# Shared expert of a gated attention and MoE layer in units of four tiles, with its adds on VectorE

**Profile.** How to read it: one execution, slowest core, us unless ns; L and a number is a source line. 1 busy time by engine, 2 the same in 40 slices (tenths; PEclk the granted TensorE clock), 3 DMA queues, 4 the chain that set the end, 5 groups by cost and what they waited for, 6 DMA issues and landing times.

```text
span 239.4 us, 4751 instructions
## 1 busy us (share of the span) xinstructions
PE 218.5 (91%) x1490; PEld 187.4 (78%) x1490; DVE 150.8 (63%) x333; ACT 118.9 (50%) x244; POOL 130.7 (55%) x121
## 2 busy tenths in 40 slices
PE   2999999999999999977897999999999999999930
PEld 2877677788899999965776879888898889888930
DVE  0499979999978989757978694373333333333310
ACT  3477768637946566655634423453334533443220
POOL 3226222463799999857649924456554655453222
PEclk9999999999999999999999999999999999999996
DMA  6835438022122344322013402222333234322322
GB/s 228 267 117 179 150 110 274 37 66 66 66 90 92 129 156 153 98 85 84 22 45 105 139 3 34 57 45 48 50 65 63 44 48 64 68 44 25 38 30 23
DMA packets 12919, 20.99 MB, mean 88 GB/s; under 512 B 2048, under 2 KB 7808, under 8 KB 12896
## 3 DMA queue, kind: packets, MB, share of 16 engines
q1 hardware_dynamic: 9104, 15.45, 19.9%
q0 software_dynamic: 3648, 4.98, 12.7%
q10 hardware_dynamic: 144, 0.26, 0.3%
HBM read 16.10 MB, written 4.59 MB: 86 GB/s over the span
## 4 chain that ended last, share of the span: by engine, by line
PE 55%; DMA 23%; DVE 9%; issue 6%; ACT 4%; POOLq 1%; SPq 0%; ACTq 0%; DVEq 0%
DMA out_dram<-probs,tok 20%; PE bankR L362 5%; PE bankP L243 5%; PE bankQ L243 4%; PE bankP L245 4%; PE bankP L244 4%; PE bankQ L244 4%; PE bankQ L245 4%; PE bankS L243 3%; PE bankS L244 3%; PE bankS L245 3%; PE bankR L409 3%; DVE spot L1112 2%; PE bankP L339 2%; ACT probs L816 2%
## 5 line engine op out<-in xcount | busy, mean ns | idle before, releaser
L1446 POOL DMA_INDIRECT out_dram<-probs,tok x19 | 30.1, 1584 | 46.3 <-ACT probs L816 25.6
L1418 POOL TENSOR_TENSOR reg<-raw,reg 128x768 fp32r<-128x768 f32 x16 | 29.5, 1845 | 5.7 <-ACT reg L770 5.5
L1437 POOL DMA_INDIRECT probs<-x2d,tok x19 | 20.5, 1079 | 9.0 <-issue 8.1
L243 PE MATMUL bankS<-reg,hT 128*128 x76 | 21.6, 284 | 1.9 <-DVE hT L1219 1.9
L1386 POOL TENSOR_TENSOR w_lo<-raw,w_hi 128x512 fp32r<-128x512 f32 x8 | 10.4, 1297 | 23.4 <-ACT w_hi L694 23.4
L1219 DVE TENSOR_TENSOR hT<-bankR,hT 128x512 fp32r<-128x512 f32 x19 | 13.1, 691 | 15.3 <-ACT hT L800 15.2
L816 ACT ACTIVATE probs<-bankS,wgt_tab 128x256 f32<-128x256 f32 x14 | 6.6, 473 | 32.1 <-DMA out_dram<-probs,tok 22.6
L244 PE MATMUL bankS<-reg,hT 128*128 x76 | 21.6, 284 | 0.0
L245 PE MATMUL bankS<-reg,hT 128*128 x76 | 21.5, 283 | 0.0
L1210 DVE TENSOR_TENSOR gT_lo<-bankS,gT_hi 128x256 fp32r<-128x256 f32 x19 | 8.0, 423 | 21.4 <-ACT gT_hi L790 21.4
L1399 POOL TENSOR_TENSOR probs<-probs,rcp 128x1024 f32<-128x1024 f32 x8 | 15.3, 1908 | 4.8 <-DVE rcp L1012 4.6
(11 more groups left out here) (232 smaller groups left out, 697.2 us busy)
## 6 DMA issues: line engine op xcount, KB each, us to landing
raw<-ffn_dram SPq DMA_DIRECT2D x18, 384.0 KB, 3.3
raw<-kvq_dram SPq DMA_DIRECT2D x6, 384.0 KB, 3.2
probs<-wo_dram SPq DMA_DIRECT2D x8, 256.0 KB, 2.7
x_sb<-x_dram SPq DMA_DIRECT2D x1, 1024.0 KB, 5.8
x2d<-xn SPq DMA_DIRECT2D x8, 128.0 KB, 1.7
out_dram<-x_sb SPq DMA_DIRECT2D x8, 128.0 KB, 1.7
probs<-x2d,tok POOLq DMA_INDIRECT x19, 2.8
out_dram<-probs,tok POOLq DMA_INDIRECT x19, 3.8
```

Source lines behind the costliest of these rows:

```text
L243: eng.matmul(acc, l_hi, r_hi, start=start, stop=False, **kw)
L1418: pool.tensor_tensor(lo, raw[:, (m + 2) % RS, :], hi.bitcast(F32), ALU.subtract).then_inc(wf_lo, 1)
L1437: pool.indirect_dma_start(out=x_blk[:, i % 4, :], out_offset=None, in_=x2d[:, :], in_offset=bass.IndirectOffsetOnAxis(ap=tok[:, i:i + 1], ...
L1446: pool.indirect_dma_start(out=out[:, :], out_offset=bass.IndirectOffsetOnAxis(ap=tok[:, i:i + 1], axis=0), in_=y_blk[:, i % 4, :], in_offs ...
```

**Timings so far.**

- median of 3 runs: 240.26 us (240.12 to 240.6)
- profiled execution, its own time: 241.17 us
- its span, first to last instruction: 239.4 us
- granted TensorE clock, mean: 0.992
- busy: PE, DVE, POOL, ACT: 218.5, 150.8, 130.7, 118.9 us

**Computes.**

```python
x = x + tanh(g_xattn[0]) * xattn(layernorm(x), ctx_1024, mask, Wq, Wk, Wv, Wo)   # x (4,256,256), 16 heads, 8 kv heads
x = x + tanh(g_ffn[0])   * ffn(layernorm(x), gate_w, w1, w3, w2, sw1, sw3, sw2)

def _swiglu(xt, wu, wg, wd):
    return silu(xt @ wu.T) * (xt @ wg.T) @ wd.T
# ffn: T = 1024 tokens, D = 256, 4 experts of H = 512, top 2, one shared expert of 256
probs = softmax(xt @ gate_w.T); topk_weight, topk_idx = top_k(probs, 2)
for e in range(4):
    y = y + combine[:, e:e+1] * _swiglu(xt, w1[e], w3[e], w2[e])
y = y + _swiglu(xt, sw1, sw3, sw2)
```

**Change tried.** The shared expert is computed in four units instead of eight tiles: a unit is four tiles (512 tokens) by one of two halves of 128 hidden columns. The weights are now the stationary operand and the tokens move, so the hidden comes out transposed and needs no turn. Silu, gate and both halves of the split work on 128 by 512; the split reads the gated hidden from SBUF (`s_hid`, now the memory of `hid_f`), no longer from PSUM. The down side stays per tile, alternating between two banks, and VectorE adds each tile from PSUM into `x_sb` with the scale `tg` in one operation, in place of ScalarE's eviction and GpSimd's add. `shared_down(7)` comes before block 0. Tile 6's x2 gets a bank of its own. `raise_e(1)` is an Exp on ScalarE. `choose` is cut in two: `below_largest(h)` (largest logit and difference) comes first; GpSimd waits for group 0's choice before `split_w(14)`. The order of the four lists is changed, and the load of the first query weights moves from ScalarE's queue to SyncE's.

```diff
-        s_hid = over("s_hid", SP2 + 2048, [P, 2, HS], F32)
...
+        sT = [over("sT_first", SP3, [P, 2, JS, 4 * P], F32R), over("sT_rest", SP2 + 2048, [P, 2, JS, 4 * P], F32R)]
...
+        s_hid = hid_f
...
-        su_ps = [bankP[:, 0, :], bankP[:, 1, :]]
-        sh_ps, sd_ps = bankQ[:, 0, 0:HS], bankQ[:, 1, 0:D]
+        su_ps = [(bankP[:, 0, :], bankP[:, 1, :]), (bankQ[:, 0, :], bankR[:, 0, :])]
...
+        sd_ps = [bankQ[:, 1, 0:D], y_acc]
+
+        x2t_ps = [bankS[:, int(n == NT - 2), 0:D] for n in range(NT)]
...
+            sp.dma_start(raw_kvq[:, 0, 2 * HD:], kvq[0, :, 2 * HD:]).then_inc(kvq_ld[0], 16)
...
+            def shared_up(u, mat):
+
+                hf, j = divmod(u, JS)
+                t = slice(hf * 4 * P, (hf + 1) * 4 * P)
+                pe.wait_ge(x2_lo, 4 * hf + 4)
+                wait(pe, s_gate, u - 1)
                 for k in range(KD):
...
+                    c = slice((mat * KD + k) * P, (mat * KD + k + 1) * P)
+                    mm = split3(pe, su_ps[j][mat], w_hi[:, j, c], w_lo[:, j, c], xT_hi[:, k, t], xT_lo[:, k, t], k == 0, k == KD - 1)
                 mm.then_inc(s_up, 1)
...
+            def shared_down(n):
+
+                hf = n // 4
+                pe.wait_ge(s_lo, JS * (hf + 1))
+                wait(pe, xf_ok, n - 1)
...
@@ -621,57 +622,49 @@
+            gate_logits(4)
             attend(7, 0)
-            gate_logits(4)
+            turn_x2(5)
             attend(7, 1)
-            turn_x2(5)
 
             pe.wait_ge(wf_lo, JS)
-            pe.wait_ge(x1_ok, NT - 2)
-            shared_up(0)
+            pe.wait_ge(x1_ok, NT - 1)
+            shared_up(0, 0)
             places(0)
+            shared_up(0, 1)
             gate_logits(5)
...
             turn_x2(6)
...
+            pe.wait_ge(pt_lo, 2 * NT)
+            shared_up(1, 0)
+            turn_x2(7)
+            shared_up(1, 1)
             gate_logits(6)
...
+            shared_up(2, 0)
+            shared_up(2, 1)
+            gate_logits(7)
             shared_down(0)
...
             shared_down(1)
...
             token_table(0)
...
+            shared_up(3, 0)
+            shared_up(3, 1)
             shared_down(2)
...
             shared_down(3)
...
+            e = [expert_of(0)]
             shared_down(4)
...
             shared_down(5)
...
+            shared_down(6)
             turn_block(0)
...
+            shared_down(7)
             pe.wait_ge(wf_lo, NM)
...
+            def raise_e(h):
+                t0, t1 = GROUPS[h]
+                act.wait_ge(lsub_ok, h + 1)
+                act.activation(lexp[:, t0:t1, :], lsub[:, t0:t1, :], ACT.Exp).then_inc(lexp_ok, 1)
...
+            def shared_split(u):
+                act.wait_ge(s_gate, u + 1)
+                act.copy(sT[u // JS][:, 0, u % JS, :], s_hid[:, u % 2, :]).then_inc(s_hi, 1)
...
             normal_x2(5)
             split_w(14)
             split_x2(5)
+            raise_e(0)
+            act.activation(warm[:, :], mhalf[:, 0:1], ACT.Silu)
+            normal_x2(6)
             shared_silu(0)
             split_w(15)
...
+            split_w(16)
+            normal_x2(7)
             split_x2(6)
             shared_split(0)
...
+            split_x2(7)
+            shared_silu(1)
+            split_w(17)
+            shared_split(1)
             shared_silu(2)
...
+            c = [tokens_of(0)]
+            shared_split(2)
             shared_silu(3)
...
+            c.append(tokens_of(1))
+            shared_split(3)
+            for i in range(2, FIRST - 1):
+                c.append(tokens_of(i))
+            raise_e(1)
             split_block(0)
...
+            c.append(tokens_of(FIRST - 1))
...
+                if i == 0:
+                    act.activation(warm[:, :], mhalf[:, 0:1], ACT.Silu)
...
+            def shared_split(u):
+                dve.wait_ge(s_hi, u + 1)
+                dve.tensor_tensor(sT[u // JS][:, 1, u % JS, :], s_hid[:, u % 2, :],
+                                  sT[u // JS][:, 0, u % JS, :].bitcast(F32), ALU.subtract).then_inc(s_lo, 1)
+
+            def add_shared(n):
+                dve.wait_ge(s_dn, n + 1)
+                dve.scalar_tensor_tensor(xtile(n), sd_ps[n % 2], tg[:, 1:2], xtile(n), ALU.mult, ALU.add).then_inc(xf_ok, 1)
...
@@ -1315,45 +1315,46 @@
             split_p(7, 0)
             split_x2(4)
             add_attention(6)
+            statistics(6)
             split_p(7, 1)
+            aggregate(6)
+            read_logits(4)
+            below_largest(0)
             choose(0)
...
             split_x2(5)
             add_attention(7)
             statistics(7)
             aggregate(7)
...
+            settle(0)
             spots(0, 0, 2)
             read_logits(5)
+            shared_gate(0)
+            split_x2(6)
+            spots(0, 2, 4)
+            split_x2(7)
             shared_gate(1)
...
             shared_split(0)
...
             read_logits(6)
...
             shared_split(1)
             select(0)
...
             list_first()
+            shared_gate(2)
             read_logits(7)
             read_tokens(0)
...
+            add_shared(0)
+            shared_split(2)
+            add_shared(1)
+            below_largest(1)
+            shared_gate(3)
+            add_shared(2)
             shared_split(3)
...
+            add_shared(3)
+            add_shared(4)
             weigh(0)
...
+            add_shared(5)
             split_block(0)
...
+            add_shared(6)
+            add_shared(7)
             choose(1)
...
             scale_x2(6)
+
+            pool.wait_ge(wpart, 3)
             split_w(14)
             scale_x2(7)
             split_w(15)
             split_w(16)
             split_w(17)
...
-            add_shared(0)
-            for n in range(1, 6):
-                add_shared(n)
-                gather(n - 1)
-            add_shared(6)
-            add_shared(7)
-            raise_e(1)
+            for i in range(FIRST):
+                gather(i)
```

More of the change, by code:

```diff
@@ L435, in turn_x2 @@
                 pe.wait_ge(xn2_ok, n + 1)
-                wait(pe, lg_rd, n)
+                if n == NT - 2:
+                    pe.wait_ge(x1_ok, NT)
+                else:
+                    wait(pe, lg_rd, min(n, NT - 2))
                 for k in range(KD):
-                    mm = pe.transpose(turn_ps[:, k * P:(k + 1) * P], xn2[:, n % 2, k * P:(k + 1) * P], ident[:, :])
+                    mm = pe.transpose(x2t_ps[n][:, k * P:(k + 1) * P], xn2[:, n % 2, k * P:(k + 1) * P], ident[:, :])
                 mm.then_inc(x2_ps, 1)
@@ L445, in gate_logits @@
                     for i, half in enumerate((xT_hi, xT_lo)):
-                        mm = pe.matmul(turn_ps[:, 0:2 * NE], half[:, k, cols(n)], gw[:, k, :], start=k + i == 0, stop=k + i == KD)
+                        mm = pe.matmul(x2t_ps[n][:, 0:2 * NE], half[:, k, cols(n)], gw[:, k, :], start=k + i == 0, stop=k + i == KD)
                 mm.then_inc(lg_ps, 1)
[L449 to L453, removed]
+            def shared_up(u, mat):
[3 more added lines that the diff above has]
+                wait(pe, s_gate, u - 1)
@@ L458, in shared_up @@
                 mm.then_inc(s_up, 1)
-            def shared_turn(n):
-                pe.wait_ge(s_gate, n + 1)
-                wait(pe, s_lo, n)
-                for j in range(JS):
[L465 to L475, removed]
+            def shared_down(n):
+                hf = n // 4
+                pe.wait_ge(s_lo, JS * (hf + 1))
+                wait(pe, xf_ok, n - 1)
+                if n == 0:
+                    pe.wait_ge(settled, 1)
+                if n == 1:
+                    pe.wait_ge(lg_rd, NT - 1)
+                for j in range(JS):
+                    mm = split3(pe, sd_ps[n % 2], sT[hf][:, 0, j, cols(n % 4)], sT[hf][:, 1, j, cols(n % 4)],
+                                w_hi[:, j, UPC:FFC], w_lo[:, j, UPC:FFC], j == 0, j == JS - 1)
@@ L754, in split_x2 @@
                 act.wait_ge(x2_ps, n + 1)
[L755 removed]
+                act.copy(xT_hi[:, :, cols(n)], x2t_ps[n].rearrange("p (k n) -> p k n", k=KD)).then_inc(x2_hi, 1)
             def split_w(m):
@@ L770, in split_w, with shared_silu @@
                 act.copy(to, raw[:, s, :]).then_inc(wf_hi, 1)
[L772 to L785 removed]
+            def raise_e(h):
+                t0, t1 = GROUPS[h]
+                act.wait_ge(lsub_ok, h + 1)
+                act.activation(lexp[:, t0:t1, :], lsub[:, t0:t1, :], ACT.Exp).then_inc(lexp_ok, 1)
+            def shared_silu(u):
+                act.wait_ge(s_up, 2 * u + 1)
+                if u == 0:
+                    act.wait_ge(pv_ps, NT)
+                wait(act, s_lo, u - 1)
+                act.activation(s_hid[:, u % 2, :], su_ps[u % JS][0], ACT.Silu).then_inc(s_silu, 1)
+            def shared_split(u):
+                act.wait_ge(s_gate, u + 1)
+                act.copy(sT[u // JS][:, 0, u % JS, :], s_hid[:, u % 2, :]).then_inc(s_hi, 1)
             def split_block(i):
@@ L886, in _ @@
             split_p(7, 1)
```

(12 more changed lines are left out.)

145 lines of the change are left out of this document (32 added, 113 removed).

**Effect.** The kernel now needs 1.3% less time.

| | before | after |
|---|---|---|
| median | 240.35 us (240.12 to 240.6, 4 runs) | 236.93 us (236.8 to 238.53, 4 runs) |
| ratio | | 0.9869, 95% interval 0.9829 to 0.9908 |
| profiled execution, its span | 241.17, 239.4 us | 236.82, 235.1 us |
| stage, see below | 84.10 us | 80.25 us |

A forecast was written before the change was run, and what follows sets the result against it. TensorE was taken to bound the kernel, with 5.9 us idle in the shared expert's stage, where VectorE's list then leads. Block 0 at 131.5 plus 2.8 and 0.6 put the mark 2.55 us sooner: 240.26 − 2.55 = 237.7 us, range 235.1 to 240.2.

The forecast's parts named there:

- The mark: First matmul of block 1 on TensorE, at 137.51 before; predicted at 134.95, −2.55 us.
- the list of steps: Shared expert to block 1: VectorE leads from the first down on; block 0 starts at 131.5.
- first down's wait: TensorE arrives at the first shared down at about 116 and waits 1.5 us for VectorE's second split, done 117.6.
- weigh: VectorE's weigh(0), after split 3 and down 4: 2.9 us, between bounds 2.3 and 4.2, against 4.17 before.
- The lock rows: VectorE operations with two SBUF operands exclude GpSimd's: the `hit` comparison takes 1.73 us beside its subtraction, 0.28 without.
- how much GpSimd and VectorE hold each other up: Before the first down: GpSimd's four splits share ports with VectorE's spots and split, ending at 116.9; second shared_split done 117.6.
- Rival A: Before the first down the locks hardly bite: first down at 115.9, −4.9 us, 235.4; chance 0.22.
- the forecast: Whole kernel: −2.55 us, 237.7; its own range −1.6 to −3.7 us, chance 0.50.
- the transposes: The hidden tile's 16 transposes leave TensorE in the shared expert: 0.2 us a pair, 1.6 us in all.
- Table loads: ScalarE loads two more tables, 1.28 us each, before the Exp and before block 0's Silu; both fit, hidden.
- B: Shared expert's stalls only renamed, downs hanging on VectorE's adds: gain 0.2 to 0.6 us, about 239.9; chance 0.14.
- C: A TensorE gap over 1.5 us before a down drops the clock to 1.2 GHz: +0.5, 240.8; chance 0.14 with anything slower.

The follow-up runs named there:

- the earlier x2 alone: Kernel before with only tile 6's statistics, gate logits and the x2 normalisation, split and turn moved earlier: 239.53 us, ratio 0.9944.
- the pair above: Changed kernel with weigh(0) in three parts in VectorE's gaps and shared_split(2) ahead of tokens_of(0): 236.55 us, ratio 0.9806; again 234.75 us, 0.9749.

**Why the prediction was right, and where its sizes were off.**

The mark moved by 3.85 us instead of 2.55. Going through the list of steps, with the 0.43 us added:

| step | predicted | measured |
|---|---|---|
| first shared matmul | 105.0 | 104.97 |
| choice ends | 105.5 | 105.3 |
| GpSimd's last subtraction ends | 116.9 | 116.2 |
| second shared split done | 117.6 | 116.75 |
| first down's wait | 1.5 | 0.78 |
| list done | 119.8 | 119.0 |
| split of unit 3 done | 125.6 | 124.8 |
| weigh starts | 127.2 | 126.3 |
| weigh takes | 2.9 | 2.47 |
| block 0 | 131.5 | 130.2 |
| block 0 to block 1 | 3.45 | 3.43 |

(131.5 with 2.8 and 0.6 is 134.9; the prediction has 134.95.)

**Right.** The steps between the splits and weigh each took what the rows of before gave, within some 0.1 us: 2.25 us for select and list (2.2), 5.0 from the table to the last split (4.9), 1.5 to weigh (1.6). The lock rows had carried over: a subtraction of two SBUF operands takes 1.39 and 2.24 us beside GpSimd, 0.68 and 0.69 without. The Trainium skill (SBUF — State Buffer, "SBUF: two separate sides") has this as an exclusive lock of the shared ports. The trace agrees.

**The first term mis-sized: how much GpSimd and VectorE hold each other up.** I had GpSimd's queue end at 116.9, and the second split 0.7 us behind it. It ended at 116.2, and the split 0.55 us behind. Three subtractions are one group in GpSimd's timeline of after, as is the scaling ahead of them:

```profile
107.17 1.40 POOL L1408 TENSOR_TENSOR rstd<-vare,mhalf 128x1 f32<-128x1 f32 x1
...
108.90 6.87 POOL L1419 TENSOR_TENSOR reg<-raw,reg 128x768 fp32r<-128x768 f32 x3
```

Three take 6.87 us, or 2.29 each, against the 1.84 of one alone, so 1.35 us of VectorE's turns lie between them, where I had put 1.7. That is 0.35 us; the first subtraction and the scaling, done at 109.4 instead of 109.7, give another 0.35, and the split behind them 0.15. These 0.85 us are most of the 1.3 by which block 0 and block 1 came sooner. Rival A wanted 1.7 us from the same place and 0.6 from weigh, 4.9 in all; about half of the one and most of the other came, and the stage ended between the forecast and A, just past the border of 3.7 between them; the time, 3.4 us by the medians, is inside the forecast.

**The second: weigh,** 2.47 us instead of 2.9. The bound from below was 2.3, from the second group with GpSimd idle. With the adds gone it lies almost there, and 0.2 us remain for the gathers, if it is they; that was not tried. These 0.43 us and the 0.85 above are the whole of the 1.3.

**Right for another reason: the transposes.** They are off TensorE; put back, they keep it busy for 1.18 us, against 1.6 taken. But before down 4 and down 7 it waits for VectorE, and with them back the stage lengthens by 0.15 us. The step-by-step list holds, since from down 0 on it goes by VectorE. As a price of that edit 1.6 us would have been ten times too much.

**Missed: what GpSimd's wait for the choice is for.** The list let the subtraction start at 105.5, behind the choice, and so had the right time; but I took that as a delay of GpSimd. Its use was not in the text: it keeps a 1.84 us subtraction from holding the last of a chain of 16-column steps. Without it the change is worth 2.45 us in the stage instead of 3.85. Since the earlier trace rows show a choice step at its bare 0.17 us with GpSimd not subtracting, and a held comparison of 128 columns at 1.73, the price could have been read there.

**Table loads.** Both are hidden, as costed. In ScalarE's timeline of after, and of the shared expert's end:

```profile
124.93 1.28 ACT L768 ACT_TABLE_LOAD   x1
126.22 0.22 ACT L768 ACTIVATE lexp<-lsub 128x16 f32<-128x16 f32 x1
...
130.47 1.28 ACT L918 ACT_TABLE_LOAD   x1
131.77 0.20 ACT L918 ACTIVATE warm<-mhalf 128x1 f32<-128x1 f32 x1
131.88 0.58 ACT L791 ACTIVATE hid_f<-bankP 128x512 f32<-128x512 f32 x1
```

The function follows the load by 0.01 to 0.02 us in both. The Trainium skill (ScalarE: Activation LUTs, "What ACT_TABLE_LOAD costs") adds a drain of some 1380 ns; neither load shows it. Block 0's Silu is done at 132.46, before TensorE's second half ends at 132.8.

**Rivals.** B had the stalls renamed. Two of them were: 1.22 and 1.60 us before down 4 and down 7, where I had put 1.7 and 2.1. But the idle time as a whole fell from 5.92 to 4.26, under the 5 to 6 I had expected. C, the clock, is no invention. It came in a kernel that stood 1.60 us before down 7, and cost 1.56 us up to the mark, not 3: the clock was low for some 3.4 us, where I had taken the 6 us of slow matmuls at the start. (The granted clock reads 1.00 from 4 to 12 us in before, so the trace doesn't show that it is the clock that makes the start slow.) But C's condition, a gap longer than 1.5 us, does not decide: both profiles of after have the same 1.60 us and keep 2.4 GHz up to the mark, and with the earlier x2 alone the clock fell 2.1 us after a wait of 1.14 us, which before has too, without a fall.

**Where the 3.85 us come from,** as far as single edits were run: 1.1 to 1.6 the earlier x2, 0.15 the transposes, nothing the load. GpSimd's wait is no gain over before by itself: there the choice's last step took its 0.17 us, and GpSimd's next subtraction began only behind it, at 107.08. It is the earlier x2 that makes the two meet, and the wait takes 1.40 us of that back. Another 0.7 to 1.2 us are left for what the change is named for, the wider units and VectorE's adds. That is by difference only: no run has them alone, and as the pair above shows, such parts need not add up.

**What to carry to other kernels.**

Where two engines exclude each other, price not only the long operations but also a tiny one that meets a long one; a wait that holds the long one back by 0.24 us was worth 1.40 here. Making one step earlier can bring such a meeting about, so look again at what it now stands beside. Work taken off the busiest engine is worth only what lies outside its waits, so ask in each stretch which engine's list ends it and sum that list. Two reorderings that use the same gap don't add: after the first, read again whether the gap is still there.

**What the runs showed of the hardware.**

- A 16-column operation of VectorE on two SBUF operands takes 0.17 us, and 1.84 to 1.85 when it starts 0.02 or 0.03 us into a subtraction of GpSimd (two kernels). It goes the other way too: GpSimd's power of one column takes 0.57 us at 103.73 and 1.40 at 107.17 in after, beside VectorE's spots (1.64 without the wait for the choice).
- With the first loads all on one queue, TensorE's first matmul starts at 3.5 to 3.7 us instead of 4.3 to 4.7; nothing of it is left at 52.
- A kernel with the same idle times of TensorE has its clock at 1.2 GHz for some 3.4 us in one execution and at 2.4 in another. What decides stays open.
- The time up to the first softmax turn differs by 1 us between executions of one kernel (52.43 and 53.41), while the waits of TensorE in the stage are the same within 0.1 us. Its cause was not looked for.
